# Routing moved into attention, with fixed regions for the experts' rows

## The diff under test

The routing phase is gone. Each expert gets a fixed region of 33 tiles in `sorted_x`, so that the row of a token no longer depends on the counts of all others. The tiles are sorted in four groups of eight. Groups 0 to 2 are gated inside attention's slots 20 to 32, two tiles a slot; group 3 (the last eight tiles) in the first eight shared items, whose up-projection has the gate's eight columns appended. Attention's slots 29 to 36 issue three scatters each, the FFN the other 40. SyncE writes blank rows behind each region's end with eight plain DMAs at run time addresses, and loads each expert tile from a row address that it reads from a table. 20 shared items come before the expert items and 12 after. The loads of expert results for the sum are issued by SyncE instead of GpSimd. Loops over the items are unrolled on SyncE and GpSimd, and on VectorE; the shared weights lie in a buffer used for queries before.

```diff
+REGION_TILES = TILES + 1
-SHARED_FIRST = 24
+SHARED_FIRST = 20
+GROUP_TILES = 8
+SORT_GROUPS = TILES // GROUP_TILES
+GROUP_PAIRS = GROUP_TILES // 2
+GATED_PAIRS = GROUP_PAIRS * (SORT_GROUPS - 1)
+GATE_SLOT = CHUNK_TILES * (CHUNKS - LEAD)
+LOGIT_SLOTS = [GATE_SLOT + GROUP_PAIRS * (g + 1) for g in range(SORT_GROUPS - 1)]
+RANK_SLOTS = [LOGIT_SLOTS[0] + 4, LOGIT_SLOTS[1] + 4, LOGIT_SLOTS[2] + 3]
+SCATTER_SLOT, SCATTERS = RANK_SLOTS[0] + 1, 3
...
+    def rank(self, pe, g, ps):
+        pe.wait_ge(keep.mask_ready, g + 1)
...
+        nc.tensor.matmul(out, keep.before[:], keep.mask[:], start=True, stop=False)
+        for far in range(1, GROUP_TILES):
+            nc.tensor.matmul(out[:, far:], keep.ones[:], keep.mask[:, 0:GROUP_TILES - far], start=False, stop=False)
+        if g >= 1:
+            nc.tensor.matmul(out, keep.ones[:], self.all_tiles(keep.sums[:, g]), start=False, stop=False)
+        return nc.tensor.matmul(out, keep.ones[:], self.all_tiles(keep.region[:]), start=False, stop=True)
...
# attention, GpSimd
+                if k >= SCATTER_SLOT:
+                    if k == SCATTER_SLOT:
+                        pool.wait_ge(keep.tokens_set, 1)
+                    done = SCATTERS * (k - SCATTER_SLOT)
+                    sorter.scatter(pool, SCATTER_TURNS[done:done + SCATTERS])
# attention, TensorE
+            def gate_transposes(j):
+                pe.wait_ge(xn_ready, 2 * j + 2)
...
+                for i in range(2):
+                    for h in range(HALVES):
+                        last = nc.tensor.transpose(project_ps[:, (HALVES * i + h) * P:(HALVES * i + h + 1) * P],
+                                                   xn_all[:, 2 * j + i, h * P:(h + 1) * P], ident[:])
+            def gate_logits(j):
...
+                for i in range(2):
+                    for h in range(HALVES):
+                        last = nc.tensor.matmul(logits_ps[:, i], gate_xt[:, i, h], keep.gate[:, h],
+                                                start=(h == 0), stop=(h == HALVES - 1))
...
+                if GATE_SLOT + 1 <= k <= GATE_SLOT + GATED_PAIRS:
+                    gate_logits(k - GATE_SLOT - 1)
+                if k in RANK_SLOTS:
+                    rank(k)
+                if GATE_SLOT <= k < GATE_SLOT + GATED_PAIRS:
+                    gate_transposes(k - GATE_SLOT)
...
-def routing_phase(nc, ctx0, io, keep):
...
# FFN
-        COMBINE_LAG = 3
+        COMBINE_LAG = 4
+        RANK_ITEM = GROUP_TILES + 5
+        ORDER = [*range(TILES - GROUP_TILES, TILES), *range(TILES - GROUP_TILES)]
...
+            sp.dma_start(w_up[:], io.w_up).then_inc(experts_in, 16)
+            sp.dma_start(w_down[:], io.w_down).then_inc(experts_in, 16)
+            sp.wait_ge(tails_ready, 1)
+            for e in range(EXPERTS):
+                row = sp.value_load(tail_row[0:1, e:e + 1], min_val=0, max_val=(REGIONS_END - 1) * P)
+                sp.dma_start(io.sorted_x[bass.ds(row, P), :], io.blank[e * P:(e + 1) * P, :]).then_inc(tails_in, 16)
...
+                if k == SHARED_FIRST:
+                    sp.wait_ge(sources_ready, 1)
+                    sp.wait_ge(tails_in, 16 * EXPERTS)
+                    sp.wait_ge(keep.spare_in, 16)
+                    sp.wait_ge(keep.sorted_in, 16 * TOP_K * TILES)
...
+                row = sp.value_load(source[0:1, k - SHARED_FIRST:k - SHARED_FIRST + 1], min_val=0,
+                                    max_val=(REGIONS_END + SPARE_TILES - 1) * P)
+                sp.dma_start(x_in[way][:], io.sorted_x[bass.ds(row, P), :]).then_inc(x_loaded[way], 16)
...
# GpSimd in the FFN: 40 scatters first, then those of the results
+            sorter.scatter(pool, SCATTER_TURNS[SCATTERED:])
```

More of the change, by code:

```diff
@@ L35 @@
 INNER_HALF = INNER // 2
[L38 to L56, removed]
 STORED = 3 * 16
@@ new lines, with __init__, then, by_tile @@
+GATE_SLOT = CHUNK_TILES * (CHUNKS - LEAD)
+LOGIT_SLOTS = [GATE_SLOT + GROUP_PAIRS * (g + 1) for g in range(SORT_GROUPS - 1)]
+RANK_SLOTS = [LOGIT_SLOTS[0] + 4, LOGIT_SLOTS[1] + 4, LOGIT_SLOTS[2] + 3]
+SCATTER_SLOT, SCATTERS = RANK_SLOTS[0] + 1, 3
+SCATTER_TURNS = [(g, n, g * GROUP_TILES + t) for g in range(SORT_GROUPS) for n in range(TOP_K) for t in range(GROUP_TILES)]
+SCATTERED = SCATTERS * (TILES + 5 - SCATTER_SLOT)
+class Sorter:
+    def __init__(self, nc, keep):
+        self.nc, self.keep, self.steps = nc, keep, keep.steps_done
+    def then(self, dve, instruction):
+        instruction.then_inc(self.keep.step, 1)
+        self.steps[0] += 1
+        dve.wait_ge(self.keep.step, self.steps[0])
+    def by_tile(self, column):
+        return column.unsqueeze(2).to_broadcast([P, GROUP_TILES, EXPERTS])
+    def all_tiles(self, row):
+        return row.unsqueeze(1).to_broadcast([P, GROUP_TILES, EXPERTS])
+    def shift(self, dve, g):
+        keep, nc = self.keep, self.nc
+        logits = keep.logits[:, g % 2]
+        self.then(dve, nc.vector.reduce_max(keep.group_col[:, 0], logits, AX.X))
+        nc.vector.tensor_tensor(keep.work[:], logits, self.by_tile(keep.group_col[:, 0]), ALU.subtract
+                                ).then_inc(keep.shift_done, 1)
+    def exponentials(self, act, g):
+        keep = self.keep
+        act.wait_ge(keep.shift_done, g + 1)
+        self.nc.scalar.activation(keep.scores[:], keep.work[:], ACT.Exp).then_inc(keep.exp_done, 1)
+    def softmax(self, dve, g):
+        keep, nc, p = self.keep, self.nc, self.keep.scores
+        tiles = slice(g * GROUP_TILES, (g + 1) * GROUP_TILES)
+        dve.wait_ge(keep.exp_done, g + 1)
+        self.then(dve, nc.vector.reduce_sum(keep.group_col[:, 0], p[:], AX.X))
+        self.then(dve, nc.vector.reciprocal(keep.group_col[:, 1], keep.group_col[:, 0]))
+        self.then(dve, nc.vector.tensor_tensor(p[:], p[:], self.by_tile(keep.group_col[:, 1]), ALU.mult))
+        self.then(dve, nc.vector.reduce_max(keep.top[:, 0, tiles], p[:], AX.X))
+    def choose(self, dve, g, n, less_eight):
+        keep, nc, p, w = self.keep, self.nc, self.keep.scores, self.keep.work
+        tiles = slice(g * GROUP_TILES, (g + 1) * GROUP_TILES)
+        self.then(dve, nc.vector.tensor_tensor(w[:], p[:], self.by_tile(keep.top[:, n, tiles]), ALU.is_equal))
+        self.then(dve, nc.vector.scalar_tensor_tensor(w[:], w[:], -float(EXPERTS), self.all_tiles(keep.iotas[:, 0]),
+                                                      ALU.mult, ALU.add))
+        self.then(dve, nc.vector.tensor_reduce(less_eight, w[:], AX.X, ALU.min))
+        self.then(dve, nc.vector.tensor_tensor(keep.hot[:, n], self.all_tiles(keep.iotas[:, 1]),
+                                               self.by_tile(less_eight), ALU.is_equal))
+    def first_choice(self, dve, g):
+        keep, nc, p = self.keep, self.nc, self.keep.scores
+        tiles = slice(g * GROUP_TILES, (g + 1) * GROUP_TILES)
+        if g >= 1:
+            dve.wait_ge(keep.row_ready, g)
+        self.choose(dve, g, 0, keep.xn_all[:, tiles, EMBED + 1])
+        self.then(dve, nc.vector.scalar_tensor_tensor(p[:], keep.hot[:, 0], -2.0, p[:], ALU.mult, ALU.add))
+    def second_choice(self, dve, g):
+        keep, nc = self.keep, self.nc
+        tiles = slice(g * GROUP_TILES, (g + 1) * GROUP_TILES)
+        self.then(dve, nc.vector.reduce_max(keep.top[:, 1, tiles], keep.scores[:], AX.X))
+        self.choose(dve, g, 1, keep.group_col[:, 0])
+        if g >= 1:
+            dve.wait_ge(keep.ranked, g)
+        self.then(dve, nc.vector.tensor_tensor(keep.mask[:], keep.hot[:, 0], keep.hot[:, 1], ALU.add))
+        self.then(dve, nc.vector.reduce_sum(keep.group_sum[:], keep.mask[:].rearrange("p t e -> p e t"), AX.X))
+        if g == 0:
+            last = nc.vector.tensor_copy(keep.sums[:, 1], keep.group_sum[:])
+        else:
+            last = nc.vector.tensor_tensor(keep.sums[:, g + 1], keep.sums[:, g], keep.group_sum[:], ALU.add)
+        last.then_inc(keep.mask_ready, 1)
+    def rank(self, pe, g, ps):
+        keep, nc = self.keep, self.nc
+        pe.wait_ge(keep.mask_ready, g + 1)
+        if g == 0:
+            pe.wait_ge(keep.ones_set, 1)
+        out = ps.rearrange("p (t e) -> p t e", e=EXPERTS)
+        nc.tensor.matmul(out, keep.before[:], keep.mask[:], start=True, stop=False)
+        for far in range(1, GROUP_TILES):
+            nc.tensor.matmul(out[:, far:], keep.ones[:], keep.mask[:, 0:GROUP_TILES - far], start=False, stop=False)
+        if g >= 1:
+            nc.tensor.matmul(out, keep.ones[:], self.all_tiles(keep.sums[:, g]), start=False, stop=False)
+        return nc.tensor.matmul(out, keep.ones[:], self.all_tiles(keep.region[:]), start=False, stop=True)
+    def place(self, dve, g, ps):
+        keep, nc = self.keep, self.nc
+        tiles = slice(g * GROUP_TILES, (g + 1) * GROUP_TILES)
+        dve.wait_ge(keep.ranked, g + 1)
+        rank = ps.rearrange("p (t e) -> p t e", e=EXPERTS).unsqueeze(1)
+        nc.vector.tensor_tensor(keep.product[:], keep.hot[:],
+                                rank.to_broadcast([P, TOP_K, GROUP_TILES, EXPERTS]), ALU.mult
```

(187 more changed lines are left out.)

523 lines of the change are left out of this document (174 added, 349 removed).

## The program it belongs to

```python
x = x + xattn(layernorm(x), ctx, ctx, Wq, Wk, Wv, Wfc, bfc)   # softmax attention, head size 8
h = layernorm(x)
scores = softmax(h @ gate_w.T)                                # 8 experts
topk_w, topk_idx = top_k(scores, 2); topk_w /= topk_w.sum(-1) + 1e-20
moe = sum over e of cw[:, e] * ((silu(g) * u) @ w2[e]),  where g, u = split(h @ w1[e])
shared = (silu(h @ sw1.T) * (h @ sw2.T)) @ sw3.T              # inner size 176
x = x + moe + shared
```

## Baseline

| | |
|---|---|
| time, median of 3 runs | 655.59 us (653.16 to 655.59) |
| the profiled execution: its time, its span | 655.31 us, 653.5 us |
| mean granted TensorE clock | 0.913 of full speed |
| busy: TensorE, VectorE, ScalarE, GpSimd | 529.8, 318.1, 280.9, 274.8 us |
| DMA | 90.89 MB, 139 GB/s over the span |

### Its profile

The page is one execution under the profiler, slowest core; times in us unless marked ns, Lnnn a source line. Parts: engine busy times, 40 slices in busy tenths (PEclk is TensorE's granted clock), DMA queues, the critical chain, the costliest instruction groups (busy, mean ns, idle before and its releaser), DMA issues. The chain is left out here.

```text
span 653.5 us, 12079 instructions
## 1 busy us (share of the span) xinstructions
PE 529.8 (81%) x3190; PEld 348.7 (53%) x3191; DVE 318.1 (49%) x898; ACT 280.9 (43%) x665; POOL 274.8 (42%) x332
## 2 busy tenths in 40 slices
PE   3846899999999999595039993399999999999950
PEld 1424456565666665332027772277777777776730
DVE  2327678887788986205813331033333333333288
ACT  3652667677676666243013331033333333333310
POOL 5653245654543443400267777223333343333500
PEclk9877899999999999799559997599999999999985
DMA  7498868565645500280034442223333333332398
GB/s 245 132 228 229 244 183 219 160 173 138 171 128 130 129 10 4 104 241 11 24 137 154 157 141 105 81 89 98 97 104 105 97 100 101 105 97 88 107 393 305
DMA packets 51846, 90.89 MB, mean 139 GB/s; under 512 B 11889, under 2 KB 41841, under 8 KB 49841
## 3 DMA queue, kind: packets, MB, share of 16 engines
q1 hardware_dynamic: 42813, 63.34, 33.9%
q0 software_dynamic: 8992, 27.05, 11.5%
HBM read 54.40 MB, written 32.28 MB: 133 GB/s over the span
## 5 line engine op out<-in xcount | busy, mean ns | idle before, releaser
L1351 PE MATMUL f_up_ps<-w_up,f_x_t 128*128 (+1 forms) x412 | 144.2, 473 | 0.5 <-ACT f_x_t L1380 0.5
L1290 POOL DMA_INDIRECT token_y<-f_y,f_y_rows x71 | 68.1, 959 | 130.6 <-DVE f_y L1420 127.4
L1404 DVE TENSOR_TENSOR f_act<-f_up_ps,f_gated 128x176 f32<-128x176 f32 x103 | 35.2, 342 | 146.0 <-ACT f_gated L1387 146.0
L780 DVE TENSOR_REDUCE row_max<-score_ps 128x8 f32<-128x512 f32 x128 | 84.5, 682 | 5.8 <-PE score_ps L477 5.1
L1351 PEld LDWEIGHTS f_up_ps<-w_up,f_x_t 128*128 128x128 f32 x412 | 71.3, 193 | 25.4 <-issue 1.7
L659 ACT ACTIVATE probs<-shift_ps 128x512 f32<-128x512 f32 x128 | 72.9, 595 | 25.6 <-PE shift_ps L497 25.5
L1394 ACT ACTIVATE f_act_t<-f_at_ps 88x256 f32<-88x256 f32 x103 | 39.1, 379 | 80.9 <-PE f_at_ps L1361 80.9
L1314 PE MATMUL f_xt_ps<-ident,f_x_in 128*128 128x128 f32 x190 | 37.3, 279 | 41.8 <-DMA f_x_in<-xn_all 21.7
L1387 ACT ACTIVATE f_gated<-f_up_ps 128x176 f32<-128x176 f32 x103 | 32.7, 317 | 87.8 <-PE f_up_ps L1351 87.8
L1368 PE MATMUL f_y_ps<-w_down,f_act_t 88*128 (+1 forms) x206 | 63.8, 391 | 3.1 <-issue 1.6
L1314 PEld LDWEIGHTS f_xt_ps<-ident,f_x_in 128*128 128x128 f32 x190 | 27.1, 144 | 67.8 <-DMA f_x_in<-xn_all 22.1
(11 more groups left out here) (152 smaller groups left out, 830.3 us busy)
## 6 DMA issues: line engine op xcount, KB each, us to landing
q_op<-q_dram SPq DMA_DIRECT2D x48, 256.0 KB
f_x_in<-sorted_x SPq DMA_DIRECT2D x71, 128.5 KB, 2.0
f_chosen<-token_y POOLq DMA_DIRECT2D x8, 1024.0 KB, 14.1
q_dram<-q_parts SPq DMA_DIRECT2D x24, 256.0 KB, 4.0
k_op<-k_dram SPq DMA_DIRECT2D x48, 128.0 KB
x_sb<-in_x SPq DMA_DIRECT2D x8, 512.0 KB, 7.4
xn_all<-in_ctx_t SPq DMA_DIRECT2D x8, 512.0 KB, 5.4
out<-x_sb SPq DMA_DIRECT2D x16, 256.0 KB, 6.0
```

Source lines behind the costliest of these rows:

```text
L780: nc.vector.reduce_max(row_max[:, p % 2, 8 * u:8 * u + 8], score_ps[u % 2][:].rearrange("p (n t) -> p n t", t=SEQ), AX.X).then_inc(max_rea ...
L1290: nc.gpsimd.indirect_dma_start(io.token_y, bass.IndirectOffsetOnAxis(ap=y_rows[k % WAYS][:], axis=0), y_sb[k % WAYS][:], None).then_inc(y_ ...
L1351: last = nc.tensor.matmul(up_ps[b][:], x_t[b][:, h], w_up[:, h, e, :], start=(h == 0), stop=(h == HALVES - 1))
```

## Measured

Faster: a run takes 7.9% less time than it did.

| | before | after |
|---|---|---|
| time, median | 655.59 us | 603.48 us (601.47 to 604.37, 4 runs) |
| span of the profiled execution | 653.5 us | 602.6 us |
| mean granted TensorE clock | 0.913 | 0.939 |
| busy: TensorE, VectorE, ScalarE, GpSimd | 529.8, 318.1, 280.9, 274.8 us | 517.8, 324.4, 276.0, 261.7 us |

The ratio is 0.9208, 95% interval 0.9174 to 0.9242. TensorE's busy time fell by 12 us, the span by 51: most of what went is waiting. The profiled execution of the changed kernel was the slowest of its four (604.37 us). A normalisation ahead of the gated slots starts at 177.5 us in the trace before, at 177.4 in the trace after and at 176.5 to 177.9 in those of the experiments, so starts read from two traces compare to about 1 us.

A forecast was written before the change was run, and what follows sets the result against it. TensorE was taken to bound attention and the 71 expert items, with routing and sorting setting the order between. 655.6 us less 50 up to the first expert item plus 5 after it gave about 610 us, range 596 to 627.

The forecast's parts named there:

- The FFN's start, put at about 303 us: End of attention: gate work and GpSimd's scatters delay it, so the FFN begins at about 303 us.
- attention's end at 266 us: Attention in the kernel before: its end taken as near 266 us, the point to which the delays were added.
- 20 us for the gate's work: Twelve attention slots: transposes, gate products, rank sums and VectorE's small operations put 20 us on attention's end.
- 13 us for GpSimd in attention's last slots: Attention's slots with three scatters each: GpSimd needs 5.8 us a slot, so attention ends some 13 us later again.
- 0.8 us a slot for the gate's products: Twelve attention slots: four gate products with as many weight loads cost TensorE about 0.8 us.
- The last 16 scatters and the first expert item, put at 65 us behind the FFN's start: FFN: 16 scatters wait for the rank at item 13, some 38 us in, take 20 us; first expert item at 368 us.
- The saving up to the first expert item: Start to first expert item: 368 us against 418, which saves 50 us.
- From there on, 5 us more: First expert item to the end, 235 us before: four more shared items add 10 us, the combination gives back 5.
- The way to the other side: Attention's last 16 slots, held by dependency chains and small transfers: 5 us each, 80 us not 33, about 657 us; slower: 0.02.

## Afterwards

### Why the prediction was right

The forecast was 610 us, with a range of 596 to 627; the kernel took 603.5 us instead of 655.6.

**The main cause.** What became short is GpSimd's queue of scatters between the last ranks and the first expert rows. With a fixed region for each expert, a tile's rows are known without the counts of later tiles, so 48 of the 64 scatters of token rows are issued before the last ranks are known: 24 in attention's last slots, 24 under shared items. Before, the first scatter started at 321.6 us, and 71 stood in one queue in front of the first expert tile, 1.27 us each; now the last ranks let GpSimd go on at 337.0 us, later than before, but only 16 scatters stand behind them. The first expert rows are loaded at 359.7 us instead of 416.4. With all 64 scatters of the changed kernel held until the last ranks it took 651.6 us: 48 of the 52 us were gone again, and TensorE's wait for expert rows grew from 6.0 to 66.5 us.

**What else it needed.** Early scatters are worth that much only because the routing work left TensorE's path too. With all scatters taken out of the kernel before (rows from a table) it took 626.1 us; with all scatters taken out of the changed kernel, 583.1 us. So the rest of the change, routing in attention and in shared items above all, is worth 43 us where scatters cost nothing, and the scatters cost 20.4 us instead of 29.6. The two parts do not add up from either end: without early scatters the rest of the change gave 4 us, and even a kernel before with no scatters at all would have gained 30, not 52. No run put back the 24 shared items ahead of the expert items, the loads of results by GpSimd or the rolled loops, so what these alone are worth is not known.

**The FFN's start, put at about 303 us.** It began at 300.7 us. The steps were attention's end at 266 us, 20 us for the gate's work and 13 us for GpSimd in attention's last slots, which makes 299; the other 4 us, from attention's end to TensorE's first item, the prediction did not name. Measured, attention's last normalisation ended at 272.1 us in the kernel before, so the starting point was 6 us too early. With no scatters in attention its last normalisation began 15.4 us later than before (286.3 against 270.9), so the second step was too large, 20 for 15.4. The 24 scatters moved the FFN's start by 12.8 us more (287.9 to 300.7), where 13 were forecast, and from GpSimd's last scatter in attention to the first item it was 3.1 us. That the sum came out within 3 us is in part luck: the early starting point made up for the large step.

Who lengthened attention was only half right. The 20 us were to be mostly TensorE's, with 0.8 us a slot for the gate's products, a price that no run shows by itself, and VectorE's small operations inside the same sum. With the gate's products, transposes and copies taken out, the kernel took 596.8 us, 6.7 less, and attention was still longer than before: VectorE was then busy for 15.1 of 16 us, and TensorE waited for its row maxima. How much of what stays is VectorE's, no run shows by itself. From the first scatter on GpSimd needs 6.1 to 6.2 us a slot (a normalisation and three scatters; the forecast had 5.8), and TensorE waits 15.4 us at the end.

**The last 16 scatters and the first expert item, put at 65 us behind the FFN's start.** The steps were 38 us until the ranks, 20 us for 16 scatters and 7 us for landing and load. The ranks' rows came 36.3 us in, the 16 scatters took 20.2 us, and the first expert tile had been loaded 61.0 us behind the start (361.7 us; the load itself began at 59.0): 4.5 us for landing and load. The saving up to the first expert item was put at 50 us and was 56.7. An FFN that began 2.3 us earlier and a stretch that was 4 us shorter are nearly all of it, and of why the forecast was 6.5 us too long.

**From there on, 5 us more.** It was 5.8 (237.1 to 242.9 us from the load's start to the end). The forecast set 10 us for four more shared items against 5 us that a shorter sum at the end gives back. The four items take 2.5 us each, and from TensorE's last up-projection to the end of the span it is 21.4 us instead of 26.2, with a last run of 30 sums on VectorE instead of 42.

**The way to the other side** was that attention's last 16 slots would each lengthen by 5 us, 80 us in all. The last normalisation began 21.6 us later (292.5 against 270.9 us). The slots lengthened from 5.15 to 6.2 us where the gate's work stands, and the longest, that of the first ranks, to 8.2 us. The small transfers of row maxima ended one wait of TensorE from 150 us on, of 1.2 us (0.7 before).

### What to carry to other kernels

Ask of every index that a sort needs whether it depends on all of the input or only on what came before it: padding the destinations to fixed regions turns a queue that starts at the end into one that runs beside other work. Then count the issuing engine's queue on both sides of the last dependency. The first expert rows wait for the later of two things, the last ranks and the end of the scatters queued ahead of them, and then for the 16 scatters behind. With eight scatters moved from attention to the FFN the queue only lost its pause ahead of the last ranks, and the time stayed (603.1 us, against 603.5); with all 24 moved the queue itself became the limit, with its last scatter at 368.7 us instead of 355.9, and the kernel took 617.0 us. Hold a part back as well as taking it away: here each half of the change alone was worth 4 or at most 30 us, and both together 52.

### What the runs showed that I had not expected

The end of a phase can be held by an engine that works for the next one: eight scatters at the end of the old routing phase delayed TensorE's start on the FFN by 6 us (336.1 against 330.1 us), although nothing in the FFN's first items needed them. The changed kernel has the same wait in another place: its scatters in attention hold TensorE's start on the FFN from 287.9 to 300.7 us, and there they pay for themselves, since without them in attention the kernel is 13.5 us slower.

SyncE needed 14.0 us to issue the eight loads of 1 MB for the sum where GpSimd had needed 6.0 us (before, then after):

```profile
615.25 6.04 POOL L1298 DMA_DIRECT2D f_chosen<-token_y  x8 [2.13 <-DMA token_y<-f_y,f_y_rows]
557.86 14.01 SPq L1205 DMA_DIRECT2D f_chosen<-token_y  x8
```

The median from issue to landing is 13.8 us with SyncE and 14.1 us with GpSimd. Whether the slower issue costs anything at the end was not tried.

TensorE came back from attention's end at half its clock. The granted clock was 0.50 from 286 to 297 us, when it had nothing to do, which is the lower of its two levels (1.2 of 2.4 GHz), and the first four up-projection products after it took 2.78 us, where the same four take 1.21 us from 309 us on. The Trainium skill (TensorE: Matmul & The Clock Gate, Part 1) names these two levels for an idle and a busy engine; this trace agrees with it.
